# VectorE's order within a step of a two-axis convolution: the next pair's low half first, the table pieces last

## The edit

It changes the order in which VectorE issues its work in each step j. No operation, wait or buffer is added or taken away.

```diff
             for j in range(PAIRS):
+                z_lo(j + 1)
                 sums(j + STAT_LEAD)
+                results(j)
                 tables(j)
-                z_lo(j + 1)
-                results(j)
```

## The computation

```python
def _L0_conv_ref(u, D, A_re0, ..., log_dt1):      # u: (2, 128, 256, 256)
    k1 = _bidir_pad(_ssm_kernel(A_re0, A_im0, C_re0, C_im0, log_dt0, 256), 256)
    k2 = _bidir_pad(_ssm_kernel(A_re1, A_im1, C_re1, C_im1, log_dt1, 256), 256)
    u_f = jnp.fft.rfftn(u, s=(512, 512), axes=(-2, -1))
    k_f = jnp.einsum('chm,chn->chmn', jnp.fft.fft(k1, n=512), jnp.fft.rfft(k2, n=512))
    y = jnp.fft.irfftn(jnp.einsum('bhmn,chmn->bchmn', u_f, k_f), s=(512, 512))[..., :256, :256]
    return (y + jnp.einsum('bhxy,ch->bchxy', u, D)).reshape(2, -1, 256, 256)

x = x + _L0_conv_ref(group_norm_32(x), D, ...)
```

## The kernel as it stood

| what | value |
|---|---|
| time, median of 3 | 737.14 us (737.12 to 737.18) |
| profiled execution: its own time, and the span in the trace | 737.1 us, 735.3 us |
| TensorE busy | 716.1 us (97%) |
| VectorE busy | 594.9 us (81%) |
| ScalarE, GpSimd busy | 529.6 us (72%), 634.0 us (86%) |
| TensorE granted clock, mean | 0.995 of full speed |
| TensorE's wait for VectorE's results, all of the run | 0.7 us, once |
| VectorE's wait for zh, all of the run | 127.9 us, 88 times |
| zl of one pair on VectorE, at 373.19 us (line 963) | 1.29 us, end of it 374.48 |
| a long piece on VectorE, at 355.57 us (line 997) | 2.46 us |
| high halves of the rows on VectorE, at 367.33 us (line 1035) | 0.67 us for two |

### Its profile

One profiled execution on the slowest core, in us unless ns is written; L12 is line 12 of the kernel. 1 busy time (PEld: TensorE's weight loads), 2 busy tenths in 40 slices (PEclk: granted clock), 3 DMA queues, 4 the chain that ended last, 5 costly groups with the idle time before them and its releaser, 6 DMA issues.

```text
span 735.3 us, 17626 instructions
## 1 busy us (share of the span) xinstructions
PE 716.1 (97%) x6826; PEld 630.4 (86%) x6826; DVE 594.9 (81%) x1037; ACT 529.6 (72%) x669; POOL 634.0 (86%) x779
## 2 busy tenths in 40 slices
PE   4899999999999999999999999999999999999998
PEld 3788888888888888888888888888888888888887
DVE  7987979699977798778987899777997877775545
ACT  6998778766776778766896767777777667676651
POOL 2399999999989998999989999899989987877770
PEclk9899999999999999999999999999999999999999
DMA  8566688976778776877878867788758788655343
GB/s 310 192 158 227 200 267 266 304 232 226 246 247 272 241 240 219 282 241 233 270 247 254 249 217 247 256 250 274 227 196 290 244 260 254 230 154 171 123 135 147
DMA packets 135762, 170.93 MB, mean 232 GB/s; under 512 B 3200, under 2 KB 69760, under 8 KB 135680
## 3 DMA queue, kind: packets, MB, share of 16 engines
q1 hardware_dynamic: 135680, 169.82, 71.3%
HBM read 101.39 MB, written 67.63 MB: 230 GB/s over the span
## 4 chain that ended last, share of the span: by engine, by line
PE 87%; POOL 8%; ACT 2%; issue 2%; DVE 1%; DMA 0%; POOLq 0%
PE y_ps L802 42%; PE z_ps L783 42%; POOL t_sb L485 3%; POOL xl L475 3%; PE gen_ps L853 1%; POOL ang L432 1%; ACT u_sb L564 1%; PE st_ps L763 0%; POOL osc L432 0%; PE p_turn L830 0%; POOL g_a L432 0%; PE z_ps L802 0%; DMA a_in<-in_params 0%; POOL r L451 0%; PE p_kturn L830 0%
## 5 line engine op out<-in xcount | busy, mean ns | idle before, releaser
L783 PE MATMUL z_ps<-W,xh 128*128 128x256 f16 x2048 | 344.3, 273 | 3.0 <-POOL xl L475 2.9
L802 PE MATMUL y_ps<-W,zh 128*128 128x256 f16 x2032 | 342.9, 273 | 0.7 <-DVE t_sb L985 0.7
L475 POOL TENSOR_TENSOR xl<-u_sb,xh 128x1024 f16<-128x1024 f32 x128 | 273.2, 2134 | 33.8 <-ACT xh L657 30.8
L783 PE MATMUL z_ps<-W,xl 128*128 128x256 f16 x1024 | 278.5, 272 | 0.0
L802 PE MATMUL y_ps<-W,zl 128*128 128x256 f16 x1016 | 275.3, 271 | 0.0
L963 DVE SCALAR_TENSOR_TENSOR zl<-z_ps,zh 128x512 f16<-128x512 f32 x256 | 164.5, 684 | 128.0 <-ACT zh L665 127.9
L665 ACT ACTIVATE zh<-z_ps 128x1024 f16<-128x1024 f32 x128 | 130.7, 1021 | 130.5 <-PE z_ps L783 128.5
L783 PEld LDWEIGHTS z_ps<-W,xh 128*128 128x128 f16 x2048 | 198.5, 98 | 29.1 <-POOL xl L475 3.7
L802 PEld LDWEIGHTS y_ps<-W,zh 128*128 128x128 f16 x2032 | 194.8, 96 | 28.7 <-issue 1.2
L485 POOL TENSOR_SCALAR t_sb<-x_sb,t_coef 128x512 f32<-128x512 f32 x256 | 204.0, 806 | 0.0
L985 DVE SCALAR_TENSOR_TENSOR t_sb<-y_ps,y_bc,t_sb 128x512 f32<-128x512 f32 x254 | 177.8, 741 | 0.7 <-PE y_ps L802 0.7
(11 more groups left out here) (160 smaller groups left out, 369.6 us busy)
## 6 DMA issues: line engine op xcount, KB each, us to landing
x_sb<-in_x SPq DMA_DIRECT2D x64, 1024.0 KB, 6.3
out<-t_sb SPq DMA_DIRECT2D x63, 1024.0 KB, 5.4
W<-v_rows SPq DMA_DIRECT2D x31, 1032.0 KB, 8.2
W<-v_rows SPq DMA_DIRECT2D x8, 129.0 KB, 3.7
g_b<-osc SPq DMA_DIRECT2D x12, 64.0 KB, 4.1
v_rows<-v SPq DMA_DIRECT2D x32, 16.0 KB
out<-t_sb SPq DMA_DIRECT2D x1, 512.0 KB, 2.7
out<-t_sb SPq DMA_DIRECT2D x2, 256.0 KB, 2.3
```

The source lines that it names most:

```text
L475: pool.tensor_tensor(xl[:, n % 4], u_sb[:, n % 4], xh[:, n % 4], ALU.subtract).then_inc(xl_done, 1)
L783: ins = pe.matmul(z_ps[:, n % 2, i, L * t:L * t + L], u[:, n % 4, 2 * i + s, t, :], W[:, g % 2, row + half, s:s + L], start=n_mm == 0, sto ...
L802: ins = pe.matmul(second_out(n, i, s), z[:, n % 2, 2 * i + t, s, :], W[:, w, row + half, t:t + L], start=n_mm == 0, stop=n_mm == 5)
```

## On the chip

The kernel now needs 8.6% more time.

The changed kernel takes 801.32 us (median of 4 runs, 798.36 to 802.43), against 737.16 us before: a ratio of 1.0862, interval [1.0847, 1.0877]. That is 64 us slower, against a forecast of 15 us and a range that ended at 763.

A forecast was written before the change was run, and what follows sets the result against it. The prediction took TensorE (97% busy) to bound the kernel and added stalls at the y-factor matmul, for W and for results: 737 + 8 + 6 + 2 = 753 us. It forecast 752 us, range 742 to 763, slower 0.86.

The forecast's parts named there:

- That TensorE bounds the kernel and VectorE's order can hardly win anything: Whole run: TensorE busy 97% of the span, waiting only 0.7 us for VectorE's results, so a new order wins almost nothing.
- The list of what becomes late: VectorE's new order: zl would end near 374.5, bn_stats 375.7, results 377.1, table pieces 378.1, the pieces 5.5 us later.
- The diagonal's stall: At part ends, TensorE's y-factor matmul waits for late table pieces: 0.9 us in six parts, 2.6 in one; together 8 us.
- The read-back of W: Filter rows stored and loaded back as W come too late for TensorE: 1 us in each of six parts, 6 us.
- Late results: Results come 1.3 us later in a step; with a 2.4 us piece, y_ps misses the next second product: 2 us.
- the prediction's sum of 16: The three added costs over 737 us: 8 us at the y-factor matmul, 6 us for W, 2 us for results.

## Looking back

### Why the prediction was wrong

Main cause: the change puts bn_stats behind zl, so the aggregated statistics of a channel group, made at the end of bn_stats, come after TensorE wants them. TensorE's small statistics matmul stands ahead of the first product at the head of every fourth step, and TensorE idled before it 29 times, 40.2 us in all, where before it never waited there. With bn_stats alone moved behind zl the kernel took 800.9 us, as slow as the full change at 801.3. With the full change and the statistics taken 13 pairs ahead instead of 12 it took 752.7 us, so that one dependency is worth 48.6 us in the changed kernel (the mean granted clock was 0.989 in the traced execution of both). Per group this is 1.7 us: 1.39 us of idle on average, and the statistics matmul, which no longer overlaps the matmuls around it (0.39 us in the chain of waits, 0.12 before).

- **That TensorE bounds the kernel and VectorE's order can hardly win anything** was right: TensorE was 97% busy, and none of the runs was faster than before.
- **The list of what becomes late** failed. The prediction asked when zl, results and the table pieces would be ready, but named bn_stats only as 1.27 us that push back the others. It did not look for who reads its output. The two numbers were in the trace: the aggregate ended at 367.07 us and TensorE took it at 369.16, a margin of 2.1 us. In the new order it follows zl, which ended at 369.21, by 1.27 + 0.26 us, and so comes near 370.7, 1.4 us after the end of the second product (369.32). Measured in the changed kernel: 1.39 us of idle at this group, 1.28 to 1.41 us at 27 of the 29.
- **The diagonal's stall**, forecast at 8 us (0.9 us in six parts, 2.6 in the one whose high and low rows share a step), was 9.0 us in seven waits: 3.4 us in the part whose rows share a step, 0.6 us in each of five parts, and 2.7 us in the last, for which the prediction had no reason. The mechanism was right; that the size came so near is partly luck.
- **The read-back of W**, forecast at 6 us beside the 8, was 2.8 us in six waits, 0.70 us in the part around 412 us. The prediction had let the diagonal's stall count against it (TensorE 0.9 us later leaves 0.3 us lacking), but then counted 1 us a part to allow for a load of 7 us; in that part the load took 6.0. How closely the two waits hang together was seen with the statistics 13 pairs ahead: there the waits were 10.0 us for the diagonal and 0.5 us for W, and with the y-factor matmul moved a step later as well none and 13.6 us, at 754.0 against 752.7 us. TensorE pays for the late pieces once.
- **Late results**, forecast at 2 us, spread over steps with a long piece, cost 1.9 us, in a single wait near the start of the run (49.75 us). The size was luck: no step of the later parts had this wait.
- **The pieces as a whole** cost 8.9 us when they alone were put last (746.1 us). With the statistics' stall taken out, what is left is 15.5 us (752.7 less 737.2), against the prediction's sum of 16. Term by term the agreement is looser: 10.0 us of waiting for the diagonal against 8, 0.5 us for W against 6, and 2.9 us for results against 2. The term it lacked is three times as large as its sum.
- **The clock** was not in the prediction. The mean granted clock fell from 0.995 to 0.989, which by 0.011 x 800.3 less 0.005 x 735.3 is an estimated 5 us of full speed. It fell after two of the 29 statistics stalls (2.78 and 2.34 us) and after the diagonal's two longest (3.38 and 2.67 us). With bn_stats alone moved the mean was 0.981, an estimated 12 us more than before, and that kernel is no faster than the full change although it has no waits for the pieces. The two moves don't add up: 8.9 us for the pieces alone and 63.7 us for bn_stats alone, but 64 us together.

That a single small matmul can hold up 24 large ones follows from the queue: in the changed kernel's trace no product started between the end of the second product (401.95 us) and the statistics matmul (403.34), and the first product started 0.25 us after it, so that nothing else was missing. The Trainium skill, "TensorE: Matmul & The Clock Gate", section "Architectural detail: the array is 16× 32×32, not 1× 128×128", says that TensorE's queue can pull weight loads ahead of matmuls in flight. The trace agrees as far as overlap shows it: the first product's weight load began at 403.48 us, while the statistics matmul (403.34 to 403.73) still ran. At the stall it did not help: the statistics matmul's own weight load began with it at 403.34, where in the kernel before it began 0.11 us ahead (369.05 and 369.16).

### What to carry to other kernels

Before an operation is moved in an engine's queue, list the readers of everything it writes, the smallest ones on the bounding engine first, and take each one's margin from the trace; a matmul of 0.28 us that heads a step's queue costs as much per stall as a large one. An operation that fills the wait for another engine is free there and is not free behind that wait: bn_stats ran while VectorE waited for zh, and behind zl it ran while TensorE waited. Before two waits on one late producer are added up, ask whether the earlier stall gives the later one its time: here they were alternatives. If such an order is wanted, one more step of lead for the data is a cheap remedy: here it took back 48.6 of 64 us, though the kernel stayed 15.5 us behind the old order.

### What the runs showed of the hardware

In the kernel with bn_stats alone moved, after a stall of 2.79 us the granted clock of TensorE fell from 1.00 to 0.50 (2.4 to 1.2 GHz), and the profile counts 6 or 7 matmuls in a microsecond in place of 11 or 12. Of that kernel's five stalls of 2.8 us four were followed by such a fall; the fifth, which ended at 188.25 us, left the clock at 1.00. In the changed kernel the stalls of 2.78 and 2.34 us at the statistics matmul were followed by a fall, and the 27 of 1.28 to 1.41 us were not. So the longer stalls can cost more than their idle time, but the same length does not always do so.
